# Attention on one core: scores of two units and maxima of a key block behind one wait, and a reordered preparation

## The diff under test

TensorE issues the scores of units u and u + 1 together at even u, behind one wait for all earlier exponentials. The two products of a key block's maxima are issued together, behind one wait for all earlier maxima (the first head keeps its waits), and they stand in units 0, 1, 3, 4, 6, 7, 9, 10, or, where the next head opens a group, in 0, 1, 3, 5, 7, 8, 10, 12. The steps that follow the maxima move along. Waits that these cover are taken out of the multiplications. The normalising of a group's key blocks moves by up to two units. In the preparation the writes of weights and biases to DRAM go ahead of those of the queries, the first maxima start at step 15 instead of 13, and the query steps come one step later.

```diff
-        def max_units(u, half):
-            at = 2 * u + half
-            return [m for m in range(MXU) if m * 7 // 4 == at]
+        def max_block(u, new_group):
+            blocks = [b for b in range(NB) if (b * 7 // 4 if new_group else b * 3 // 2) == u]
+            return blocks[0] if blocks else None
+        def max_steps(new_group):
+            return (13, 14, 15) if new_group else (11, 13, 14)
...
-        FIRST_MAX = 4 + LOW
+        FIRST_MAX = HV - 1
-        NORM_AT = [21 + 22 * b // 5 for b in range(NB)]
+        NORM_AT = [21 + 32 * b // 7 for b in range(NB)]
...
+            sp.wait_ge(s["wsp_ready"], 1)
+            sp.dma_start(w_scr, two_part(wsp)).then_inc(s["w_out"], 16)
+            sp.wait_ge(s["wkc_ready"], 2)
+            sp.dma_start(b_scr, bk).then_inc(s["w_out"], 16)
             sp.wait_ge(s["qTl_ready"], 1)
...
-            for h in range(G):
-                load_head_queries(sp, keep, q_scr, 0, h)
-            sp.dma_start(d_scr, keep.ctxT[:]).then_inc(keep.d_out, 16)
+            load_head_queries(sp, keep, q_scr, 0, 0)
             for c in range(NC4):
...
                 if c == 0:
-                    sp.wait_ge(s["wsp_ready"], 1)
-                    sp.dma_start(w_scr, two_part(wsp)).then_inc(s["w_out"], 16)
-                    sp.dma_start(b_scr, bk).then_inc(s["w_out"], 16)
+                    for h in range(1, G):
+                        load_head_queries(sp, keep, q_scr, 0, h)
+            sp.dma_start(d_scr, keep.ctxT[:]).then_inc(keep.d_out, 16)
...
 (max_unit)
-                if not (isinstance(n, int) and n == 0 and u < 2):
-                    pe.wait_ge(s["mx_ready"], n * MXU + u - 1)
+                if n == 0:
+                    wait(pe, "mx_ready", u - 1)
+                elif t == 0:
+                    pe.wait_ge(s["mx_ready"], n * MXU + u)
 (scores)
-                wait(pe, "p_ready", n * UN + u - 1)
+                if u % 2 == 0:
+                    wait(pe, "p_ready", n * UN + u)
 (weighted)
-                pe.wait_ge(s["p_ready"], n * UN + u + 1)
 (sums)
-                pe.wait_ge(s["pair_ready"], pair + 1)
 (batch, after the four weighted units)
+                pe.wait_ge(s["pair_ready"], n * UN // 2 + 2 * j + 1)
 (group, TensorE)
-                        scores(n, h, u)
+                        if u % 2 == 0:
+                            scores(n, h, u)
+                            scores(n, h, u + 1)
...
-                        for m in max_units(u, 0) if ahead else ():
-                            unit_of(m)
+                        b = max_block(u, new_group)
+                        if ahead and b is not None:
+                            unit_of(QT * b)
+                            unit_of(QT * b + 1)
```

More of the change, by code:

```diff
@@ L576, in queries @@
                     act.activation(qsq, q, ACT.Square).then_inc(s["qsq_ready"], 1)
-                if k == 6:
+                if k == 7:
                     act.wait_ge(s["par_ready"], 1)
@@ L746, in group @@
                     n = g * G + h
+                    new_group = h == G - 1
+                    all_known, _, rows_turned = max_steps(new_group)
                     for u in range(UN):
@@ L749, in group @@
                         if ahead:
-                            if u == 15:
+                            if u == rows_turned:
                                 max_rows(n + 1, (h + 1) % G)
-                            for m in max_units(u, 0):
-                                row_max(n + 1, m)
+                            b = max_block(u, new_group)
+                            if b is not None:
+                                row_max(n + 1, QT * b)
+                                row_max(n + 1, QT * b + 1)
                         t = h * UN + u
@@ L762, in group @@
                         if ahead:
-                            for m in max_units(u, 1):
-                                row_max(n + 1, m)
-                            if u == 13:
+                            if u == all_known:
                                 minus_max(n + 1)
@@ L792, in queries @@
                     dve.tensor_scalar(qv, qv, 1.0 / HD, 1e-6, ALU.mult, ALU.add).then_inc(s["qvar_ready"], 1)
-                if k == 4:
+                if k == 5:
                     dve.wait_ge(s["qpow_ready"], 2)
                     dve.tensor_tensor(q, q, bc(qrs, 2, HD), ALU.mult).then_inc(s["q_ready"], 1)
-                if k == 7:
+                if k == 8:
                     dve.wait_ge(s["qT_ready"], 4)
@@ L1137, in group @@
                                 output((t - 60) // 2, range(NG - 1))
-                        if u == 14 and ahead:
+                        if u == max_steps(new_group)[1] and ahead:
                             turn_max(n + 1)
                         if u == 5 and n:
+                            pe.wait_ge(s["pair_ready"], n * UN // 2)
                             sums(n - 1, (h - 1) % G, UN // 2 - 1)
@@ L1147, in group @@
                             fold(n - 1, (h - 1) % G)
-                        for m in max_units(u, 1) if ahead else ():
-                            unit_of(m)
             pe.wait_ge(s["ident_done"], 1)
@@ L1173, in _ @@
                     project(0, k, True)
-                if k == 5:
+                if k == 6:
                     turn_queries()
@@ L1186, in _ @@
             group(NG - 1, False)
+            pe.wait_ge(s["p_ready"], NG * G * UN)
             batch(NG * G - 1, 3)
+            pe.wait_ge(s["pair_ready"], NG * G * UN // 2)
             sums(NG * G - 1, G - 1, UN // 2 - 1)
```

## The computation

```
q = _ln((x @ Wq + bq).reshape(b, s1, H, HD), qn_w, qn_b)
kv = jnp.concatenate([y_main @ Wk + bk, y_main @ Wv + bv], axis=-1)
kv = kv.reshape(b, s2, H, 2 * HD)
k = _ln(kv[..., :HD], kn_w, kn_b)
v = kv[..., HD:]
s = jnp.einsum('bhqd,bhkd->bhqk', q, k) * SCALE
p = jax.nn.softmax(s, axis=-1)
ctx = jnp.einsum('bhqk,bhkd->bhqd', p, v)
```

## The kernel as it stood

| what | value |
|---|---|
| median time of 3 runs | 814.58 us (810.17 to 815.88) |
| the profiled execution: time / span | 814.58 / 812.9 us |
| busy: PE (TensorE) / PEld (weight load) | 685.3 / 517.7 us |
| busy: DVE (VectorE) / ACT (ScalarE) / POOL (GpSimd) | 504.2 / 373.7 / 287.2 us |
| first and last scores of the attention start | 94.5 / 531.3 us |
| granted clock in 160 to 200, 280 to 320, 400 to 440 us | 0.87, 0.91, 0.91 |
| granted clock in 80 to 100 us | 0.50 |

### Profiler output for the unedited kernel

How to read it: one execution, slowest core, us unless ns; L and a number is a source line. 1 busy time by engine, 2 the same in 40 slices (tenths; PEclk the granted TensorE clock), 3 DMA queues, 4 the chain that set the end, 5 groups by cost and what they waited for, 6 DMA issues and landing times. The chain is left out here.

```text
span 812.9 us, 13444 instructions
## 1 busy us (share of the span) xinstructions
PE 685.3 (84%) x5093; PEld 517.7 (64%) x5093; DVE 504.2 (62%) x906; ACT 373.7 (46%) x695; POOL 287.2 (35%) x230
## 2 busy tenths in 40 slices
PE   4794699987989969999789897957979649999997
PEld 2684377754667646677455454517955439999986
DVE  4765657865677765677657764223882356777774
ACT  2364245564546655456545543512751424444441
POOL 1365148754665854486634532310000100000000
PEclk9997599998999989999989988976999769999999
DMA  9425632223312125222057433103510403345400
GB/s 244 121 108 178 144 77 57 62 59 80 86 45 65 40 63 123 54 60 64 20 126 190 116 63 117 40 1 132 185 34 1 114 2 107 107 117 159 150 4 27
DMA packets 49085, 71.95 MB, mean 89 GB/s; under 512 B 18414, under 2 KB 30110, under 8 KB 48894
## 3 DMA queue, kind: packets, MB, share of 16 engines
q1 hardware_dynamic: 43710, 64.81, 30.0%
q10 hardware_dynamic: 5312, 6.29, 2.9%
HBM read 40.79 MB, written 5.00 MB: 56 GB/s over the span
## 5 line engine op out<-in xcount | busy, mean ns | idle before, releaser
L514 POOL TENSOR_TENSOR probs_room<-probs_room 128x512 f32<-128x512 f32 x128 | 167.1, 1322 | 199.7 <-PE ps_o L1097 182.4
L613 ACT ACTIVATE probs_room<-ps_e 128x512 f32<-128x512 f32 x256 | 148.6, 598 | 161.4 <-PE ps_e L1077 159.5
L715 DVE TENSOR_REDUCE row_max<-ps_m 128x1 f32<-128x512 f32 (+1 forms) x256 | 168.9, 682 | 84.7 <-PE ps_m L1048 83.3
L1048 PE MATMUL ps_m<-k_stack,q_group 96*128 96x512 f32 (+1 forms) x256 | 116.7, 468 | 22.6 <-DVE row_max L715 12.1
L1077 PE MATMUL ps_e<-q_group,k_stack 99*128 99x256 f32 x512 | 116.5, 311 | 12.6 <-DVE q_group L729 10.0
L1077 PEld LDWEIGHTS ps_e<-q_group,k_stack 99*128 99x128 f32 x512 | 93.2, 199 | 45.7 <-issue 15.5
L485 POOL TENSOR_TENSOR k_rstd<-k_var,minus_half 128x16 f32<-128x16 f32 x32 | 94.4, 2949 | 2.5
L1048 PEld LDWEIGHTS ps_m<-k_stack,q_group 96*128 96x128 f32 x256 | 50.4, 202 | 56.3 <-issue 28.6
L1097 PE MATMUL ps_o<-probs_room,ones_hd 128*32 128x256 f32 x512 | 52.9, 401 | 3.6 <-POOL probs_room L514 3.6
L1087 PE MATMUL ps_o<-probs_room,v 128*32 128x256 f32 x512 | 41.0, 412 | 0.0
L1087 PE MATMUL ps_o<-probs_room,v_new 128*32 128x256 f32 x512 | 41.0, 414 | 0.0
(11 more groups left out here) (343 smaller groups left out, 1404.0 us busy)
## 6 DMA issues: line engine op xcount, KB each, us to landing
k_stack<-k_T_hi SPq DMA_DIRECT2D x128, 128.0 KB, 2.4
k_stack<-k_T_lo SPq DMA_DIRECT2D x64, 128.0 KB, 2.4
down_rows<-L_ffn_down_proj_w SPq DMA_DIRECT2D x8, 704.0 KB
v<-ctx SPq DMA_DIRECT2D x8, 512.0 KB, 5.1
gate_rows<-L_ffn_gate_proj_w SPq DMA_DIRECT2D x8, 512.0 KB, 4.0
up_rows<-L_ffn_up_proj_w SPq DMA_DIRECT2D x8, 512.0 KB, 5.2
x<-L_attn_W_in ACTq DMA_DIRECT2D x14, 256.0 KB, 2.9
w_scratch<-k_stack SPq DMA_DIRECT2D x1, 2048.0 KB, 7.8
```

Source lines behind the costliest of these rows:

```text
L514: pool.tensor_tensor(prs[:, pair % 2, :], probs(n * UN + 2 * j), probs(n * UN + 2 * j + 1), ALU.add).then_inc(s["pair_ready"], 1)
L613: act.activation(probs(i), ps_e[u % 2][:], ACT.Exp).then_inc(s["p_ready"], 1)
L715: dve.reduce_max(mx[:, t, kb:kb + 1], ps_m[u % 2][:, 0:keys_in(kb)], AX.X).then_inc(s["mx_ready"], 1)
L1048: pe.matmul(ps_m[u % 2][:, 0:m], qg[0:3 * HD, h, t * P:(t + 1) * P], kst[h % 2][0:3 * HD, kb * BK:kb * BK + m], start=True, stop=True).the ...
```

## Timing with the edit

Change in run time: +5.2%.

The kernel became slower: 857.3 us median (851.83 to 861.39) against 815.2 us for the kernel before in the same comparison, a ratio of 1.0525 with a 95% interval of 1.0472 to 1.0577. The profiled execution took 851.83 us (span 850.1 us).

What follows compares the result with a forecast made beforehand. TensorE was taken to bound the attention, unevenly, with a nearly full queue in heads with projection work. The terms 15 + 4 + 4 - 9 gave 14 us gained: 801 us, between 782 and 818.

Steps and rivals of the forecast that it cites:

- The step that failed: Attention: projection steps fill most gaps left by pairing; 4 us gained over nine heads, 9 us lost in six others.
- those 9 us: Last heads of three groups and three heads of the last group: nothing fills the gaps, 1.5 us lost each.
- The largest gain: Normalised key blocks, last one turned two units later: 10 of 12.8 us back, about 2 us more per group: 15 us.
- The preparation: TensorE stands 6.10 us for a key stack load before a 2 MB write; earlier weight writes, later maxima return 4 us.
- The way to the other side: Overlap loss of 3 to 4 us in every head, lower clock: about 845 us; slower by over 1% had chance 0.16.

## Review

### Why the prediction was wrong

A gain of 14 us was forecast, to 801 us; the kernel took 857.3 us, 5.25% more than before.

- **The step that failed.** It was argued that pairing the scores costs little, since the projection work that TensorE issues after a pair fills the time of the pair's two exponentials: 4 us gained in nine heads with projections, 9 us lost in six heads without. In fact TensorE waited 26.6 us for exponentials in those nine heads, 7.3 us in the last heads of the first three groups, and 14.5 us in the last group, where the kernel before had 1.8 us in all. The projection did not hide the second exponential but delayed it. ScalarE runs its list in the order written: exponential, copy of projected values, exponential. The copy waits for the projection, which TensorE issues after the pair. In the trace the second exponential started 2.85 us after the first (290.21 against 287.36), and TensorE then stood 1.42 us. In the last group copies of turned weights stand there instead. A consumer's list was left as it was while the producer's list was put in pairs.
- **The main cause, shown.** TensorE waited 48.4 us for exponentials ahead of scores, in place of 1.8 us, and in 45.9 us of it ScalarE had run other work between a pair's two exponentials. With only ScalarE's list reordered, so that a pair's exponentials follow one another, this wait fell to 10.7 us and the time from 857.3 to 820.7 us (ratios to the kernel before of 1.0525 and 1.0094). With the scores issued singly again, and ScalarE's list as in the change, the kernel took 820.1 us, the same within the intervals: with the order mended, pairing behind one wait has no net cost here.
- The Trainium skill has the rule in "TensorE: Matmul & The Clock Gate", section "Architectural detail: the array is 16× 32×32, not 1× 128×128": ScalarE's and VectorE's queues are strict FIFO, and only TensorE may pull weight loads ahead. The trace agrees: the ready exponential started 0.28 us after the start of the copy ahead of it (290.21 after 289.93), and 2.85 us after the exponential before it.
- **The blocks of maxima were mis-sized.** They were seen as part of those 9 us. With the maxima issued singly and the scores still in pairs, the kernel took 833.3 us; with maxima in blocks and single scores, 820.1 us; with neither, 814.5 us. Pairs alone cost 2.3%, blocks alone 0.7%, both 5.2%, so each makes the other dearer. Undoing the blocks took 13.8 us of waiting for maxima (18.2 to 4.4) and 13.9 us of waiting for exponentials (48.4 to 34.5) away. What the blocks cost by themselves lies in the last group alone, in the profiled executions: it took 116.4 us with them and 105.3 us without, while the first three groups took 332.7 and 335.5 us.
- **The largest gain was not there.** Moving the normalising of key blocks two units later was to bring 15 us (the terms named for it add up to 16), by taking away a wait of 12.8 us. That wait did go, but others came. Between two kernels that differ in this move alone, 8.5 us less of waiting for normalised blocks stand against 5.6 us more for the load of the key stack (a head's keys as maxima and scores read them) and 1.7 us more for exponentials, and the ratio to the kernel before went from 0.9930 to 1.0008. With this move alone (and the waits taken out of the multiplications) the kernel took 824.4 us against 815.6, 1.0% slower. A wait read off a row was counted as a gain without asking what waits for the moved work next.
- **The preparation was right in its mechanism, and its number partly by luck.** A gain of 4 us was forecast, from a wait of 6.10 us for a key stack load; alone the new order brought about 5 us (810.8 against 815.6 us), and the waits for the key stack ahead of the attention fell from 9.1 to 0.9 us. But it started the attention 9.3 us earlier, more than twice the forecast. In the profiled execution the first head gave 1.4 us of that back, and the stage behind the attention, where nothing was changed, 5.1 us.
- **The way to the other side** named the right direction and nearly the size: 3 to 4 us lost in every head, also where projections should fill it, and 845 us. The waits for exponentials were 2.3 to 4.2 us a head. Its reason, an overlap lost by the pairing, left out ScalarE's order: with this order mended, and the pairs kept, 4.3 of the 5.25 percentage points that the change lost were gone.

Still open is the last group: with only ScalarE's list reordered it took 119.9 us, 14.6 more than with neither pairing; 11.1 us are what the blocks of maxima cost there without pairs, though TensorE's wait for the maxima grew by 5.5 us only, and the rest was not taken apart. Open too is why the clock is lower where the normalising was moved, and why the stage behind the attention is 2.7 to 5.5 us longer in every changed kernel that was profiled.

### What to carry to other kernels

When a producer's work is grouped, write down the list of each consumer beside it: an in-order engine may hold a copy between two consumptions that now waits for work issued after the whole group. Work counts as filler for a wait only if the engine that one waits for does not itself wait for that work. And before a wait is counted as a gain, look where the work that is moved will stand, and which load or step waits for it next: here the wait moved on to the key stack.

### What was not expected of the hardware's behaviour

An earlier start of the attention did not bring the next head's keys earlier by as much. These rows are of the kernel before and then of the kernel with the new preparation and the later normalising but neither pairing: the first products of the second head's maxima.

```profile
95.83 1.19 PE L1048 MATMUL ps_m<-k_stack,q_group 96*128 96x512 f32 x2 [0.55 <-issue]
```

```profile
91.01 1.19 PE L1061 MATMUL ps_m<-k_stack,q_group 96*128 96x512 f32 x2 [3.00 <-issue]
```

The attention starts 7.3 us earlier, but TensorE then stands 3.00 us in place of 0.55. The profile names no releaser ("issue"); the kernel waits there for the load of the second head's first keys, and in both traces the product follows the landing of that load's last part within 0.1 us. That part was issued 6.6 us earlier (86.04 against 92.63) but took 4.9 us to land in place of 3.1, so it landed only 4.8 us earlier (90.92 against 95.74). The first head took 27.4 us in place of 24.0, and 2.45 of these 3.4 us are this wait. With the new preparation alone it was 2.4 us, and the first head took 25.4 us.

The clock is a smaller part at most. In both kernels TensorE starts the attention at its lower level, 1.2 GHz (0.50 of 2.4), and these are the first 10 us (the clock is the number after POOL's):

```profile
95.00:105.00 10.00, 9.45 (x49) 6.63 (x48) 5.27 (x8) 4.18 (x7) 3.63 (x3) 0.59 0.68 148
```

```profile
88.00:98.00 10.00, 7.00 (x34) 5.10 (x35) 4.75 (x7) 3.58 (x6) 2.56 (x2) 0.50 0.76 168
```

TensorE is busy 7.00 us there in place of 9.45. How much of the remaining 1 us of the first head the clock took is not shown.
